# A decoder layer on eight cores: moving the second batch of input loads from between bias strips 8 and 9 to behind strip 15

## The chip, the cores and the metric

The kernel runs on the eight cores of one Trainium2 chip. Each core has five engines with queues of their own: TensorE (PE; its weight loads are listed apart as PEld), VectorE (DVE), ScalarE (ACT), GpSimd (POOL) and SyncE (SP), which here does nothing but issue transfers. The metric is the device time of the slowest core, in microseconds.

## The reference, cut to what matters

There are four sequences of 512 rows and 256 channels. Three blocks follow each other, each with a layer norm and a residual:

```
x = x + attention(layernorm(x))        # 16 heads of width 16, relative position bias, softmax over 512 keys
x = x + mlstm(layernorm(x), ctx, ctx)  # 4 heads of width 64, decays from two gates, RMS norm with a scale
x = x + moe(layernorm(x))              # one attention head, then 8 experts 256 -> 1024 -> 256, all of them weighted
```

In the attention, `scores = q k^T / 4 + bias[h, q, k]`, where the bias depends on the head and on `k - q` alone (32 buckets).

## The kernel before

Two cores share a sequence. Both compute the first two blocks for all 512 rows, and each computes the expert layer for its own 256 rows.

**The attention goes by units.** There are 16 heads with four tiles of 128 query rows each, so 64 units, u = 4 h + t, in this order on every engine: PE multiplies q by k (L444) for unit u, DVE adds the bias and takes the row maximum (L591), POOL subtracts the maximum (L314), PE turns the tile around (L455) four units later, ACT exponentiates two tiles at once (L347). Four heads make a group; six units into the next group, PE starts to multiply the group's probabilities by the values, in each of four successive units (L467). Here u36 means the bias step of head 9, tile 0.

**Three kinds of data come by DMA while the units run.** (1) For each group a *stack*, the q and k of its four heads spread over partitions (`q_stack`, `k_stack`): six transfers of 128 KB, two slots. `load_stack` for groups 2 and 3 waits until PE has made the scores of the group that used the slot before (`scored` at 16 and 32). (2) For each head a *strip* of 448 KB (`strip`), the bias lines of that head for 128 query rows, read from a scratch tensor in DRAM; eight slots. `load_strip(h)` for h of 8 and more waits until DVE is done with head h - 8 (`maxed`). (3) What the later blocks need: `load_second` issues ten small inputs (`half_is` to `w_gate`, L730), the context rows `lin_v` in four transfers (L732) and the 768 KB of `w_ffn` (L734), 15 transfers in all.

All of these are issued by SP, one after the other, in the order in which `sync` is written. SP's queue stands still at a wait, with all that is written behind it.

**Who waits for the second batch.** After the 64 units POOL waits for all ten small inputs before `rms_row` (L897); PE waits for `lin_v` before the products with the decayed scores (L1136) and for `w_ffn` before it folds weights (L1187); behind the whole attention part SP issues the expert weights `w_raw` (L884), 2 MB each, three at once, as soon as `maxed` reaches 64, and ACT starts to split the first of them at L974.

PE starts the scores of unit u only when DVE has taken u - 3 out of the PSUM bank (`maxed`), so a DVE that waits for a strip stops PE three units later.

Of the kernel before, what the change touches and what calls it, by code (L numbers as in the profile page):

```python
# [60 lines left out]
def build_layer(nc, x, ctx_in, ctx_cols, own, w_qkv_t, w_proj_t, b_proj, rel_table, onehot,  # L61
# [3 lines left out]
    with ExitStack() as whole:  # L65
        shared = Shared(nc, whole, ctx_in, ctx_cols, own, gate_w, gate_bias, rms_scale, w_ffn, w_key, b_query, bv_cols, ffn_rows,
                        wg, bg, b1, b2)

        attention = attention_part(nc, whole, shared, x, w_qkv_t, w_proj_t, b_proj, rel_table, onehot, bias_dram,
                                   qk_dram)  # L70
        mixing = mixing_part(nc, whole, shared, w_exp, out)
# [28 lines left out]
def attention_part(nc, sems, s, x, w_qkv_t, w_proj_t, b_proj, rel_table, onehot, bias_dram, qk_dram):  # L100
# [6 lines left out]
    with ExitStack() as ctx:  # L107
# [92 lines left out]
        def load_stack(engine, which, g):  # L200

            stack, high_rows, low_rows = ((q_stack, 0, 2 * HD), (k_stack, HD, 0))[which]
            if g == 0:
                engine.wait_ge(hi_stored[which], 16)
            else:
                engine.wait_ge(qk_stored[which][g], 32)
            high, low = (qk_dram[which, part, g].rearrange("(h d) n -> d h n", d=HD) for part in range(2))
            if g < 2:
                engine.wait_ge(stack_zero, 2 * g + which + 1)
            if g >= 2:  # L210

                engine.wait_ge(scored, GROUP * TT * (g - 1))
            for at in (high_rows, high_rows + HD):
                engine.dma_start(stack[at:at + HD, g % 2].bitcast(F32), high).then_inc(stacks_loaded[g % 2], 16)  # L214
            if g == 0:
                engine.wait_ge(qk_stored[which][g], 16)
            engine.dma_start(stack[low_rows:low_rows + HD, g % 2].bitcast(F32), low) \
                .then_inc(stacks_loaded[g % 2], 16)

        def sync(sp):  # L220
            for t in range(TT):
                sp.dma_start(x_in[:, t, :], x[t * P:(t + 1) * P, :]).then_inc(x_loaded[t], 16)
            sp.dma_start(biased[0:BUCKETS, 0, 0:HEADS], rel_table).then_inc(table_loads, 16)
            sp.dma_start(biased[0:BUCKETS, 1:3, :], onehot).then_inc(table_loads, 16)
            sp.dma_start(w_qkv[:], w_qkv_t.rearrange("(c p) n -> p c n", p=P)).then_inc(qkv_loaded, 16)
            for to, of in ((w_proj[:], w_proj_t.rearrange("(c p) n -> p c n", p=P)), (b_row[:], b_proj)):
                sp.dma_start(to, of).then_inc(setup_loads, 16)
            s.load_first(sp)

            def load_strip(h):  # L230

                if h >= STRIPS:
                    sp.wait_ge(s.maxed, TT * (h - STRIPS + 1))
                sp.dma_start(strip[:, h % STRIPS, :], bass.AP(tensor=bias_dram, offset=h * 2 * SEQ,
                                                             ap=[[1, P], [1, STRIP]])).then_inc(strip_loaded[h % STRIPS], 16)

            def store_halves(which, g):

                m, rows_of = 2 * (g // 2) + which, slice((g % 2) * GROUP * HD, (g % 2 + 1) * GROUP * HD)
                sp.wait_ge(lo_done, m + 1)  # L240
                for i in range(2):
                    sp.dma_start(qk_dram[which, i, g], qk_half[rows_of, m, i].bitcast(F32)) \
                        .then_inc(qk_stored[which][g], 16)

            def store_first(which):

                for i, (done, stored) in enumerate(((hi_done, hi_stored[which]), (lo_done, qk_stored[which][0]))):
                    sp.wait_ge(done, which + 1)
                    sp.dma_start(qk_dram[which, i, 0], qk_half[0:GROUP * HD, which, i].bitcast(F32)) \
                        .then_inc(stored, 16)  # L250

            def load_first_strip(columns, loaded):
                sp.dma_start(strip[:, 0, columns], bass.AP(tensor=bias_dram, offset=columns.start,
                                                           ap=[[1, P], [1, columns.stop - columns.start]])) \
                    .then_inc(loaded, 16)

            store_first(0)

            sp.wait_ge(bias_stored, 16)
            load_first_strip(slice(STRIP - SEQ, STRIP), first_strip_end)  # L260
            store_first(1)
            load_stack(sp, 0, 0)
            load_stack(sp, 1, 0)
            load_first_strip(slice(0, STRIP - SEQ), strip_loaded[0])
            load_strip(1)
            for which in range(2):
                store_halves(which, 1)
            load_strip(2)
            load_strip(3)
            for which in range(2):  # L270
                load_stack(sp, which, 1)
            for g in range(2, GROUPS):
                load_strip(g + 2)
                for which in range(2):
                    store_halves(which, g)
            load_strip(6)
            load_strip(7)
            for which in range(2):
                load_stack(sp, which, 2)
            load_strip(8)  # L280
            s.load_second(sp)
            for h in range(9, 12):
                load_strip(h)
            for which in range(2):
                load_stack(sp, which, 3)
            for h in range(12, HEADS):
                load_strip(h)

        def gpsimd(pool):
            pool.memset(ident[:], 0.0).then_inc(setup_pool, 1)  # L290
            pool.memset(flip[:], 0.0).then_inc(setup_pool, 1)
            pool.wait_ge(setup_pool, 2)
            pool.affine_select(out=ident[:], in_=ident[:], compare_op=ALU.not_equal, fill=1.0, base=0,
                               pattern=[[-1, P]], channel_multiplier=1).then_inc(setup_pool, 1)
            pool.affine_select(out=flip[:], in_=flip[:], compare_op=ALU.not_equal, fill=1.0, base=-(P - 1),
                               pattern=[[1, P]], channel_multiplier=1).then_inc(setup_pool, 1)
            pool.memset(eps[:], LN_EPS).then_inc(setup_pool, 1)
            pool.memset(values[:], 0.0).then_inc(setup_pool, 1)
            pool.wait_ge(setup_pool, 6)
            pool.memset(values[:, :, :, HD:HD + 1], 1.0).then_inc(setup_pool, 1)  # L300

            pool.wait_ge(ln_out, TT)
            for slot in range(2):
                for stack in (q_stack, k_stack):
                    pool.memset(stack[:, slot].bitcast(F32), 0.0).then_inc(stack_zero, 1)
            s.constants(pool)
            pool.wait_ge(setup_loads, 16 * 2)
            for t in range(TT):
                pool.wait_ge(x_loaded[t], 16)
                pool.tensor_tensor(x2[:, t, :], x_in[:, t, :], b_row[:], ALU.add).then_inc(s.x_biased, 1)  # L310
            for u in range(UNITS):

                pool.wait_ge(s.maxed, u + 1)
                pool.tensor_scalar(biased[:, u % RING, :], biased[:, u % RING, :], -1.0,  # L314
                                   row_max[:, u % RING:u % RING + 1],
                                   ALU.mult, ALU.add).then_inc(shifted, 1)
# [241 lines left out]
        def vector(dve):  # L558
# [73 lines left out]
            for step in range(END):  # L632
                at_step(step)
            last_group()
        return sync, gpsimd, scalar, tensor, vector


# [1000 lines left out]
```

## Time and profile before

| what | us |
|---|---|
| median of three runs | 269.41 |
| the three runs | 269.36, 269.41, 272.06 |
| the profiled execution | 268.01 |
| its span, slowest core (core 7) | 266.3 |
| spans of cores 0 to 7 | 258.8, 263.3, 252.2, 264.5, 265.6, 260.5, 261.4, 266.3 |

The profile is of one execution, on core 7 unless another is named; times count from the first instruction of that core. The 1.7 us between span and time lie outside what the trace shows.

### The profile page before, as it was taken

How to read it: one execution, taken by the hardware profiler on the slowest of the kernel's cores; microseconds unless marked ns; L12 is line 12 of the kernel's file. 1: busy time of each engine (PE TensorE's matmuls, PEld its weight loads, DVE VectorE, ACT ScalarE, POOL GpSimd, SP SyncE). 2: the span in 40 equal slices, each digit the busy share in tenths (PEclk: the TensorE clock that was granted, in tenths of full speed). 3: DMA queues.
4: the chain of work that ended last, by engine and by line, in shares of the span. 5: the costliest groups of instructions: out<-in, count | busy, mean ns of one | idle time of the engine just before them, and what ended most of it. 6: DMA issues, size and time to landing. Idle time of an engine off the chain costs nothing.

```text
span 266.3 us, 4675 instructions; the slowest of 8 cores (252.2 to 266.3 us)
## 1 busy us (share of the span) xinstructions
PE 241.0 (90%) x1670; PEld 198.4 (75%) x1670; DVE 171.5 (64%) x437; ACT 153.6 (58%) x310; POOL 73.3 (28%) x121
## 2 busy tenths in 40 slices
PE   6793697998099999999999899999999999999995
PEld 6342586476047658777679775899999999999995
DVE  3331396375037845695689875588878888788742
ACT  1434055456015646172554433597999999999852
POOL 4694386565056845000333240000000000000000
PEclk9898599999959999995999999999999999999999
DMA  6858999999997002998500000004352826000001
GB/s 122 247 84 157 224 196 272 167 181 202 259 194 255 2 2 101 308 318 308 229 2 1 0 2 0 0 2 148 169 201 118 315 44 276 1 2 1 0 2 39
DMA packets 12631, 34.30 MB, mean 129 GB/s; under 512 B 4616, under 2 KB 6160, under 8 KB 11584
## 3 DMA queue, kind: packets, MB, share of 16 engines
q1 hardware_dynamic: 12576, 33.94, 46.8%
q8 instruction: 13, 0.21, 0.3%
q14 instruction: 10, 0.08, 0.1%
q10 hardware_dynamic: 32, 0.07, 0.1%
HBM read 31.58 MB, written 2.42 MB: 128 GB/s over the span
## 4 chain that ended last, share of the span: by engine, by line
PE 67%; DMA 15%; DVE 6%; issue 5%; SPq 4%; ACT 2%; DVEq 0%; POOL 0%
PE ps L1274 17%; PE ps L1289 17%; DMA k_stack<-scratch_qk 7%; PE ps L455 7%; DMA scratch_qk<-qk_half 5%; PE ps L444 4%; PE ps L1109 3%; PE ps L467 3%; DMA w_qkv<-in_w_qkv_t 3%; PE ps L1136 2%; SPq L214 1%; PE ps L1254 1%; PE ps L495 1%; PE ps L1211 1%; PE ps L411 1%
## 5 line engine op out<-in xcount | busy, mean ns | idle before, releaser
L591 DVE CUSTOM_DVE_ANT_0 biased<-ps,strip 128x512 f32<-128x512 f32 x64 | 42.0, 690 | 38.1 <-PE ps L444 24.4
L1274 PE MATMUL ps<-x_half,w_half 128*128 128x256 f32 x384 | 56.0, 282 | 0.5 <-ACT x_half L1042 0.5
L347 ACT ACTIVATE probs<-ps 128x1024 f32<-128x1024 f32 x32 | 32.7, 1025 | 38.2 <-PE ps L455 38.2
L314 POOL TENSOR_SCALAR biased<-biased,row_max 128x512 f32<-128x512 f32 x64 | 43.4, 693 | 36.8 <-DVE row_max L591 36.7
L1274 PEld LDWEIGHTS ps<-x_half,w_half 128*128 128x128 f32 x384 | 49.8, 188 | 0.7 <-ACT x_half L1042 0.7
L1289 PE MATMUL ps<-w_half,h_hi 128*128 128x256 f32 x256 | 48.4, 281 | 0.0
L444 PE MATMUL ps<-k_stack,q_stack 128*128 128x512 f32 x64 | 32.5, 517 | 16.1 <-DMA k_stack<-scratch_qk 9.1
L1395 DVE TENSOR_TENSOR w_half<-w_raw,w_half 128x512 fp32r<-128x512 f32 x64 | 43.6, 689 | 0.9
L1289 PEld LDWEIGHTS ps<-w_half,h_hi 128*128 128x128 f32 x256 | 39.2, 188 | 0.6 <-issue 0.3
L1540 DVE TENSOR_TENSOR h_lo<-ctxT,h_hi 128x256 fp32r<-128x256 f32 x64 | 27.2, 424 | 19.3 <-ACT h_hi L1055 18.4
L455 PE MATMUL ps<-flip,biased 128*128 128x128 f32 x256 | 39.4, 280 | 0.0
L455 PEld LDWEIGHTS ps<-flip,biased 128*128 128x128 f32 x256 | 32.9, 145 | 4.8 <-issue 0.7
L1289 PE MATMUL ps<-w_half,h_lo 128*128 128x256 f32 x128 | 35.9, 281 | 0.0
L1052 ACT ACTIVATE ctxT<-ps,bias 128x256 f32<-128x256 f32 x64 | 30.5, 477 | 8.6 <-PE ps L1274 5.6
L1065 ACT ACTIVATE w_half<-w_raw 128x512 fp32r<-128x512 f32 x56 | 35.4, 633 | 0.0
L444 PEld LDWEIGHTS ps<-k_stack,q_stack 128*128 128x128 f32 x64 | 13.0, 205 | 28.5 <-DVE row_max L591 14.6
L1055 ACT ACTIVATE h_hi<-ps,bias 128x256 fp32r<-128x256 f32 x64 | 30.1, 470 | 0.0
L1289 PEld LDWEIGHTS ps<-w_half,h_lo 128*128 128x128 f32 x128 | 24.1, 188 | 0.0
L467 PE MATMUL ps<-probs,values 128*32 128x512 f32 x96 | 13.9, 652 | 0.0
L905 POOL TENSOR_SCALAR_AFFINE_SELECT area<-area 128x128 f32<-128x128 f32 x16 | 4.8, 309 | 26.3 <-ACT area L956 26.1
L1109 PE MATMUL ps<-m_xnT,k_pad 128*128 128x512 f32 (+3 forms) x32 | 11.2, 481 | 0.1
L1136 PEld LDWEIGHTS ps<-lin_v,area 128*128 128x128 f32 x80 | 9.4, 192 | 0.2
(203 smaller groups left out, 280.0 us busy)
## 6 DMA issues: line engine op xcount, KB each, us to landing
w_raw<-in_w_exp SPq DMA_DIRECT2D x8, 2048.0 KB, 8.2
strip<-scratch_bias SPq DMA_DIRECT2D x15, 448.0 KB, 10.1
scratch_qk<-qk_half SPq DMA_DIRECT2D x16, 128.0 KB, 7.3
q_stack<-scratch_qk SPq DMA_DIRECT2D x12, 128.0 KB, 8.3
k_stack<-scratch_qk SPq DMA_DIRECT2D x12, 128.0 KB, 8.9
w_qkv<-in_w_qkv_t SPq DMA_DIRECT2D x1, 768.0 KB, 7.4
w_ffn<-in_w_ffn SPq DMA_DIRECT2D x1, 768.0 KB, 6.5
x_in<-in_x SPq DMA_DIRECT2D x4, 128.0 KB, 2.9
```

Source lines behind the costliest of these rows:

```text
L314: pool.tensor_scalar(biased[:, u % RING, :], biased[:, u % RING, :], -1.0, row_max[:, u % RING:u % RING + 1], ALU.mult, ALU.add).then_inc( ...
L347: act.activation(probs[:, h % PROB_HEADS, :, t * P:(t + 2) * P].rearrange("p k (a q) -> p a k q", a=2), ps[:, bank:bank + 2, :].rearrange( ...
L444: pe.matmul(ps[:, SCORE_BANKS[step % len(SCORE_BANKS)], :], q_stack[:, g % 2, h % GROUP, t * P:(t + 1) * P], k_stack[:, g % 2, h % GROUP, ...
L455: mm = pe.transpose(ps[:, TURN_BANKS[u % 4], k * P:(k + 1) * P], biased[:, u % RING, k * P:(k + 1) * P], flip[:])
L591: dve.tensor_tensor_reduce(out=biased[:, step % RING, :], in0=ps[:, SCORE_BANKS[step % len(SCORE_BANKS)], :], in1=strip[:, h % STRIPS, at: ...
L1052: act.activation(hidden[:, n % HR, :], ps[:, n % ZR, 0:OWN], ACT.Relu, bias=bias).then_inc(hid_done, 1)
L1055: act.activation(h_hi[:, n % HR, :], ps[:, n % ZR, 0:OWN], ACT.Relu, bias=bias).then_inc(hi_done, 1)
L1065: act.activation(w_half[:, e % 2, 0, i, at], w_raw[:, e % RAW, i, at], ACT.Copy).then_inc(w_hi_done, 1)
L1274: mm = pe.matmul(ps[:, n % ZR, 0:OWN], w_half[:, e % 2, wh, 0, c * HID + k * P:c * HID + (k + 1) * P], x_half[:, xh, c, :], start=(i == 0 ...
L1289: mm = pe.matmul(ps[:, 4 + 2 * (e % 2) + i, 0:CH], rhs[:, n % HR, i * P:(i + 1) * P], w_half[:, e % 2, wh, 1, k * CH:(k + 1) * CH], start= ...
L1395: dve.tensor_tensor(w_half[:, e % 2, 1, i, at], w_raw[:, e % RAW, i, at], w_half[:, e % 2, 0, i, at].bitcast(F32), ALU.subtract).then_inc( ...
L1540: dve.tensor_tensor(h_lo[:, n % HR, :], hidden[:, n % HR, :], h_hi[:, n % HR, :].bitcast(F32), ALU.subtract).then_inc(lo_done, 1)
```

## The change

`load_second` is called behind the last strip and no longer behind strip 8. Nothing else is changed; the lines behind the edit move up by one, so that L730 is L729 after it and L884 is L883.

```diff
             load_strip(7)
             for which in range(2):
                 load_stack(sp, which, 2)
-            load_strip(8)
-            s.load_second(sp)
-            for h in range(9, 12):
+            for h in range(8, 12):
                 load_strip(h)
             for which in range(2):
                 load_stack(sp, which, 3)
             for h in range(12, HEADS):
                 load_strip(h)
+            s.load_second(sp)
```

On SP's queue before, this is the end of the second batch and what stands behind it: strips 9 to 11 and the first transfers of the stack of group 3.

```order
L730 DMA b_rows<-in_b 8x256
L730 DMA w_gate<-in_wg 128x16
L732 DMA lin_v<-in_ctx_in 128x4x64 x4
L734 DMA w_ffn<-in_w_ffn 128x1536
L234 DMA strip<-scratch_bias 128x896 x3
L214 DMA q_stack<-scratch_qk 16x4x512 x2
L217 DMA q_stack<-scratch_qk 16x4x512
```

Now the strips 8 to 11 stand in one row right behind the stack of group 2, and the stack of group 3 right behind them.

```order
L214 DMA k_stack<-scratch_qk 16x4x512 x2
L217 DMA k_stack<-scratch_qk 16x4x512
L234 DMA strip<-scratch_bias 128x896 x4
L214 DMA q_stack<-scratch_qk 16x4x512 x2
L217 DMA q_stack<-scratch_qk 16x4x512
```

So strips 9 to 11 have moved up past 15 transfers. Further down on the same queue, the second batch now stands between strips 12 to 15 and the expert weights:

```order
L234 DMA strip<-scratch_bias 128x896 x4
L729 DMA half_is<-in_own 128x2
L729 DMA b_query<-in_b_query 128x2
L729 DMA w_key<-in_w_key 128x514
L729 DMA bv_cols<-in_bv_cols 128x256
L729 DMA out_row<-in_ffn_rows 128x256
L729 DMA bg_row<-in_bg 128x8
L729 DMA rms_row<-in_rms_scale 128x64
L729 DMA bias<-in_b 128x64
```

Behind these come its remaining rows (`b2_rows`, `w_gate`, `lin_v`, `w_ffn`) and then `w_raw`; the second batch has moved past three strips, the stack of group 3 and four more strips. The order on the other engines is as before.

## Rows read from the trace of the kernel before

**Rows 1.** The page's head: span, and which core it is.
```profile
span 266.3 us, 4675 instructions; the slowest of 8 cores (252.2 to 266.3 us)
```

**Rows 2.** Chain that ended last, from 58 to 95 us: start, length, what.
```profile
65.58 7.06 issue
```

**Rows 3.** DVE in order of time: start, length, operation; in brackets, idle before it.
```profile
62.30 0.69 DVE L591 CUSTOM_DVE_ANT_0 biased<-ps,strip 128x512 f32<-128x512 f32 x1 [1.33 <-DMA strip<-scratch_bias]
...
72.64 0.69 DVE L591 CUSTOM_DVE_ANT_0 biased<-ps,strip 128x512 f32<-128x512 f32 x1 [7.81 <-issue]
...
87.06 0.68 DVE L591 CUSTOM_DVE_ANT_0 biased<-ps,strip 128x512 f32<-128x512 f32 x1
...
101.73 0.69 DVE L591 CUSTOM_DVE_ANT_0 biased<-ps,strip 128x512 f32<-128x512 f32 x1
```

**Rows 4.** SP's queue in order of time: start, time spent issuing, line, transfer.
```profile
49.41 0.64 SPq L234 DMA_DIRECT2D strip<-scratch_bias  x1
50.09 0.69 SPq L730 DMA_DIRECT2D half_is<-in_own  x1
...
63.51 0.60 SPq L734 DMA_DIRECT2D w_ffn<-in_w_ffn  x1
64.16 1.84 SPq L234 DMA_DIRECT2D strip<-scratch_bias  x3
66.09 1.52 SPq L214 DMA_DIRECT2D q_stack<-scratch_qk  x2
...
102.46 115.58 SPq L884 DMA_DIRECT2D w_raw<-in_w_exp  x8
```

**Rows 5.** Transfers issued at 49.41, 63.51, 64.16, 65.4, 69.17, 71.5, 102.46: last column, us to landing.
```profile
strip<-scratch_bias SPq DMA_DIRECT2D x1, 448.0 KB, 12.8
w_ffn<-in_w_ffn SPq DMA_DIRECT2D x1, 768.0 KB, 6.5
strip<-scratch_bias SPq DMA_DIRECT2D x1, 448.0 KB, 8.4
strip<-scratch_bias SPq DMA_DIRECT2D x1, 448.0 KB, 10.5
k_stack<-scratch_qk SPq DMA_DIRECT2D x1, 128.0 KB, 12.7
strip<-scratch_bias SPq DMA_DIRECT2D x1, 448.0 KB, 14.8
w_raw<-in_w_exp SPq DMA_DIRECT2D x1, 2048.0 KB, 10.2
```

**Rows 6.** Packets of the DMA engines in 58 to 60 us and in 62 to 64 us.
```profile
DMA packets 163, 0.37 MB, mean 186 GB/s; under 512 B 50, under 2 KB 50, under 8 KB 162
...
DMA packets 1682, 0.44 MB, mean 219 GB/s; under 512 B 1605, under 2 KB 1675, under 8 KB 1681
```

**Rows 7.** PE in order of time: scores of u31, u39 and u48.
```profile
59.12 0.48 PE L444 MATMUL ps<-k_stack,q_stack 128*128 128x512 f32 x1
...
73.39 0.79 PE L444 MATMUL ps<-k_stack,q_stack 128*128 128x512 f32 x1 [6.39 <-DVE row_max L591]
...
85.97 0.48 PE L444 MATMUL ps<-k_stack,q_stack 128*128 128x512 f32 x1
```

**Rows 8.** Busy time by engine from 72 to 84 us; then granted TensorE clock, DMA share, GB/s.
```profile
72.00:84.00 12.00, 10.61 (x57) 5.55 (x58) 5.91 (x18) 3.51 (x4) 5.26 (x8) 0.72 1.00 268
```

**Rows 9.** POOL and ACT in order of time: first users of the second batch and of w_raw.
```profile
103.19 0.38 POOL L897 TENSOR_SCALAR rms_row<-rms_row 128x64 f32<-128x64 f32 x1
...
114.94 1.65 ACT L974 ACTIVATE w_half<-w_raw 128x512 fp32r<-128x512 f32 x3
```

**Rows 10.** Span and clock of core 4, and its DVE at u32 and u63.
```profile
core 4: 265.6 us, clock 0.948
...
62.80 0.69 DVE L591 CUSTOM_DVE_ANT_0 biased<-ps,strip 128x512 f32<-128x512 f32 x1 [1.93 <-PE ps L455]
...
101.23 0.69 DVE L591 CUSTOM_DVE_ANT_0 biased<-ps,strip 128x512 f32<-128x512 f32 x1
```

## The prediction

> **What bounds the kernel now.** I read the chain of waits first, for stretches in which no engine works, then the engine that waits there, then the queue that feeds it. The span is 266.3 us [rows 1], the time of this execution 268.0. The chain's last 90 us are TensorE at work on the experts, which this change doesn't touch. In the attention it shows one long hole: 7.06 us from 65.58 on in which nothing runs [rows 2]. DVE's rows tell what it is. Between the bias steps u35 and u36 it stands still for 7.81 us [rows 3], and the only thing that u36 waits for and that is new is strip 9, the first strip of head 9. The label "issue" says merely that the profile found no releaser; the transfers give it. Strip 9 was issued at 64.16 [rows 4] and took 8.4 us to land [rows 5], so it was there at 72.6, and u36 starts at 72.64.
>
> Why so late? SP issued strip 8 at 49.41 and then spent from 50.09 to 64.11 on the 15 transfers of the second batch [rows 4], none of which anybody uses before 103.19, when POOL reaches `rms_row` [rows 9]. So the stall has two causes in a row: SP's own time of 14.0 us, and the time that the DMA engines need for the batch. The second is seen in the landings: strip 8 landed at 49.41 + 12.8 = 62.2, `w_ffn`, the last of the batch, at 63.51 + 6.5 = 70.0 [rows 4, 5]. That is 7.8 us of engine time, much of it for tiny packets: 1605 of 1682 packets from 62 to 64 us were under 512 B, against 50 of 163 just before [rows 6].
>
> The stall costs a little more than itself. PE waits 6.39 us for DVE and then runs at half its clock for a while: the score matmul that takes 0.48 us elsewhere takes 0.79 [rows 7], and the granted clock of the stretch from 72 to 84 us is 0.72, a mixture of the two levels [rows 8].
>
> **What the change does, part by part.**
>
> Strips 9 to 11 are issued right behind strip 8, about 0.6 us apart, from 50.1 to 52. No semaphore holds them: strip 11 asks for the bias steps of head 3, up to u15; the stack ahead of strip 8 asks for the score of u15 already, and one bias step takes 0.69 us [rows 3], while that stack and strip 8 take SP until 50. On the DMA engines they now stand right behind strip 8, which lands at 62.2 as before, since nothing ahead of it moved. How long a strip takes there isn't shown for this place. Two bounds from the nearest rows: strips 12 to 15 landed between 69.17 + 12.7 = 81.9 (the last stack transfer ahead of them) and 71.5 + 14.8 = 86.3, so 1.1 us each; strip 9 landed 2.6 us after `w_ffn` did [rows 4, 5]. Strip 9 then lands between 63.3 and 64.8. It is needed where the wait began, at 72.64 - 7.81 = 64.83 [rows 3]. Both ends are in time, so I take the stall to be gone, with nothing left of it. I lean on 1.1, since those strips too followed something else in a full queue. Strips 10 and 11, needed 4 and 8 units later, follow at the same pace and are hidden by the units.
>
> The stack of group 3 waits for the score of u31, which ends at 59.6 [rows 7]; SP reached it only at 66.09 and will now stand there, with strips 12 to 15 and the whole second batch behind it, until 59.6. Nobody waits for those yet. It took the engines from strip 11 (65.4 + 10.5 = 75.9) to 81.9, so 6.0 us [rows 5]. Now it follows strip 11 at 65.5 to 70.0, and lands between 71.5 and 76.0. Before, PE took it up for u48 at 85.97 [rows 7]; if 9.4 us are gained ahead of it (below), at 76.6. Strip 12 follows 1.1 to 2.6 us later, at 72.6 to 78.6, and is needed by u48 at 77.7. So a new wait is between 0 and 0.9 us; I take 0, for the pace of 1.1.
>
> Then the 16 units from u32 to u48, which took 87.06 - 62.30 = 24.76 us, go as those from u48 on do, which have the same work and no wait for a transfer: 15 steps in 101.73 - 87.06 = 14.67 us, and 0.7 for the sixteenth, 15.4 [rows 3]. Gain on core 7: **9.4 us**, 7.8 of it the stall itself and 1.6 the slow clock behind it and PE's refilling.
>
> The second batch moves to the end. SP issues strips 12 to 15 from about 63 to 66 and then the batch; at its pace of before this takes until 80, and with the 6.5 us of `w_ffn` it lands at about 86. Its first user is POOL, which now comes at 103.19 - 9.4 = 93.8; PE uses `lin_v` and `w_ffn` much later still. Cost 0, hidden by the 15 to 16 units of the last group; 7 us of cover are left. The expert weights stand behind the batch, and SP reaches them at 102.46 - 9.4 = 93.1, again 7 us after the batch has landed. The first took 10.2 us [rows 5] and landed at 112.7; ACT takes it up at 114.94 [rows 9], so 2.3 us more are spare.
>
> The Trainium skill ("DMA: Bandwidth & Descriptors", Rules for kernel authors) says to issue a transfer early, compute, and wait for it late; by that alone, moving the batch back by some 15 us is a step in the wrong direction. The rows put the price at zero as long as those 7 us last; where they don't, it is the third rival below.
>
> **The sum.** The slowest core counts, and the others gain differently. Core 4 runs from u32 at 62.80 to u63 at 101.23, 38.43 us [rows 10]; 15.4 + 14.67 = 30.1 are left, a gain of 8.4, and its 265.6 become 257.2. Core 7's 266.3 become 256.9. The other six had spans of 264.5 and less and stall at the same place, so I expect none of them to come out above these two. So the slowest core ends at 257.2, **9.1 us earlier**: 258.9 for the profiled execution. The median of the runs is 1.4 us above that execution; I take the same difference from it, 269.41 - 9.1 = **260.3**.
>
> **Rivals.**
>
> *The strips take the engines from what stands ahead of them.* If the engines shared out their time over all queued transfers, 1.3 MB of strips would delay the stack of group 2 and strip 8, which u32 waits for: three strips at 1.1 to 1.5 us, about 4 us given back at u32, 264.3. Against it: landings come in the order of issue (62.2, 70.0, 72.6, 75.9, 81.9, 86.3), and the tiny packets, queued from 50 on, are hardly seen until strip 8 is in [rows 4 to 6]. The Trainium skill ("DMA: Bandwidth & Descriptors", Queues, rings and completion order) says that completion is not in order of issue, as data descriptors carry no barrier, though each engine takes its ring in order; the landings here show no overtaking. Chance 0.08.
>
> *The wait moves to group 3.* If stack and strip 12 take 2 to 4 us longer than bounded, since all cores now read strips at the same moment, u48 waits that long and PE's clock falls again: 262.5 to 265. For it: the cover is 0 to 5 us. Against it: the queue is as full as before and has less to do ahead of it. Chance 0.07.
>
> *The second batch delays the expert weights, and the kernel gets slower.* The batch must drain later than 93.1 to touch them, later than 95.4 for ACT to notice, and for a time above that of before it must take the 9.1 us back as well and drain at about 105, 25 us after its last issue instead of 6.5. Then 272 or more. Nothing in the landings points to such a delay. Chance 0.02.
>
> *The strips aren't really issued earlier* (a semaphore, or SP held up by a full queue): 269. SP spent 0.6 us per strip in the full queue [rows 4]. Chance 0.03.
>
> **How the numbers follow.** The forecast, 260.3, has a chance of 0.80. Its own range: down to 258.6, if the runs fall like the profiled execution (268.0 - 9.4, core 7's gain); up to 262.5 with 0.9 of new wait and the spread of the runs. A measurement here can tell about 1%, 2.7 us, from no change. The range is 258.3 to 264.5, which takes in the first rival and most of the second. Faster by over 1% is the forecast with both first rivals less a little, 0.94; within 1%, 0.04; slower, 0.02.
>
> **What the changed profile would show.** Right: SP issues four strips in a row at about 50 and the batch after 65; DVE has no wait over 1 us between u35 and u36; u32 to u48 takes 15 to 16 us; PE's clock stays at 1 through the attention; the small packets appear behind 75 us, and `w_raw` goes out near 93. Wrong: u32 starting later than 63.5 (first rival), a wait at u48 (second), ACT waiting at its first `w_raw` (third). It would also be wrong if another stall, so far hidden behind this one, showed up on a core other than 7.

## The result, and the profile after

| | before | after |
|---|---|---|
| median, us | 269.40 | 260.48 |
| runs, us | 269.36 to 272.06 (4) | 259.82 to 261.11 (4) |
| profiled execution, us | 268.01 | 261.11 |
| mean over the cores of u32 to u36, us | 8.82 | 2.63 |
| mean over the cores of u32 to u48, us | 22.52 | 16.22 |
| mean over the cores of u16 to u32, us | 17.33 | 17.93 |
| start of u32, mean and latest core, us | 60.41, 62.80 | 62.15, 64.77 |

The ratio is 0.968, with a 95% interval of 0.964 to 0.972. The kernel is 8.9 us faster; 9.1 were forecast. The last four rows of the table are starts of DVE's bias steps and differences between them, read on each of the eight cores as in [rows 3, 10]. From u48 to u63 each core takes 14.67 or 14.68 us in both kernels. In some executions, whatever the kernel, one die shows a lower granted clock (about 0.86 on its slow cores, 0.94 to 0.99 on the others) and the time is some per cent longer; the experiments below give times and cores without these.

The page's head: the slowest core is now core 1 and no longer core 7.

```profile
span 259.4 us, 4675 instructions; the slowest of 8 cores (252.1 to 259.4 us)
```

DVE on core 4, at u32, u36, u48 and u63, as [rows 3, 10] before. No wait stands in front of u36 or u48. From u32 to u36 it is 2.45 us, and this number stands on six other cores too (2.44 or 2.45). From u32 to u48 it is 15.79.

```profile
62.18 0.69 DVE L590 CUSTOM_DVE_ANT_0 biased<-ps,strip 128x512 f32<-128x512 f32 x1 [1.25 <-DMA strip<-scratch_bias]
...
64.63 0.69 DVE L590 CUSTOM_DVE_ANT_0 biased<-ps,strip 128x512 f32<-128x512 f32 x1
...
77.97 0.68 DVE L590 CUSTOM_DVE_ANT_0 biased<-ps,strip 128x512 f32<-128x512 f32 x1
...
92.64 0.69 DVE L590 CUSTOM_DVE_ANT_0 biased<-ps,strip 128x512 f32<-128x512 f32 x1
```

The exception is core 1, on DVE again: u32, u35 and u36. Its u32 to u36 takes 3.92 us. What u36 waits for there is PE, not a strip.

```profile
63.78 0.69 DVE L590 CUSTOM_DVE_ANT_0 biased<-ps,strip 128x512 f32<-128x512 f32 x1 [2.62 <-DMA strip<-scratch_bias]
...
66.42 0.69 DVE L590 CUSTOM_DVE_ANT_0 biased<-ps,strip 128x512 f32<-128x512 f32 x1 [0.58 <-PE ps L443]
67.70 0.69 DVE L590 CUSTOM_DVE_ANT_0 biased<-ps,strip 128x512 f32<-128x512 f32 x1 [0.58 <-PE ps L443]
```

PE on core 1 shows why: it had waited 2.66 us for the stack of group 2, and then ran at half its clock, 0.78 us for a score in place of 0.48, as in [rows 7].

```profile
62.89 0.51 PE L443 MATMUL ps<-k_stack,q_stack 128*128 128x512 f32 x1 [2.66 <-DMA k_stack<-scratch_qk]
...
64.33 0.78 PE L443 MATMUL ps<-k_stack,q_stack 128*128 128x512 f32 x1
```

Two windows of core 1, columns as in [rows 8]: the granted clock behind that wait is 0.72, and in the stretch of [rows 8] it is now 1.00.

```profile
63.00:69.00 6.00, 6.00 (x32) 5.17 (x33) 3.99 (x11) 2.20 (x3) 3.25 (x5) 0.72 1.10 188
72.00:84.00 12.00, 12.00 (x90) 8.81 (x87) 8.42 (x25) 6.70 (x8) 7.54 (x12) 1.00 0.96 238
```

SP's queue on core 1, as [rows 4]: four strips at once at 51, the stack of group 3 held until 59.87, the second batch from 65.99 to 84.4, the expert weights at 96.97.

```profile
51.02 4.11 SPq L234 DMA_DIRECT2D strip<-scratch_bias  x4
59.87 0.79 SPq L214 DMA_DIRECT2D q_stack<-scratch_qk  x2
...
63.82 2.12 SPq L234 DMA_DIRECT2D strip<-scratch_bias  x4
65.99 0.62 SPq L729 DMA_DIRECT2D half_is<-in_own  x1
...
83.80 0.60 SPq L733 DMA_DIRECT2D w_ffn<-in_w_ffn  x1
96.97 1.28 SPq L883 DMA_DIRECT2D w_raw<-in_w_exp  x3
```

Landings on core 1, as [rows 5]: strip 8 issued at 51.02, and `w_ffn` issued at 83.80. The batch was in at 89.7, 7.3 us before SP came to `w_raw`; 7 were forecast.

```profile
strip<-scratch_bias SPq DMA_DIRECT2D x1, 448.0 KB, 12.6
...
w_ffn<-in_w_ffn SPq DMA_DIRECT2D x1, 768.0 KB, 5.9
```

The packets of core 1, as [rows 6], from 62 to 64 and from 82 to 84 us: the tiny ones have gone from the stretch in which strip 9 is wanted to one in which nobody waits.

```profile
DMA packets 236, 0.72 MB, mean 359 GB/s; under 512 B 28, under 2 KB 28, under 8 KB 236
...
DMA packets 1168, 0.31 MB, mean 154 GB/s; under 512 B 1108, under 2 KB 1160, under 8 KB 1168
```

The first users of the batch and of `w_raw`, on POOL and ACT of core 1, as [rows 9]: neither waits for its data.

```profile
97.71 0.38 POOL L896 TENSOR_SCALAR rms_row<-rms_row 128x64 f32<-128x64 f32 x1
...
109.45 1.65 ACT L973 ACTIVATE w_half<-w_raw 128x512 fp32r<-128x512 f32 x3
```

### The profile page after: what moved, and what is told of

Read it like the earlier page. It is cut to its first block, busy times and chain, and to the rows that moved or that the text cites. A ratio compares the mean times of both kernels' runs of the same rounds, so it can differ in the third digit from the quotient of the medians.

```text
span 259.4 us, 4675 instructions; the slowest of 8 cores (252.1 to 259.4 us)
## 1 busy us (share of the span) xinstructions
PE 238.2 (92%) x1670; PEld 196.8 (76%) x1670; DVE 171.8 (66%) x437; ACT 153.8 (59%) x310; POOL 73.5 (28%) x121
## 4 chain that ended last, share of the span: by engine, by line
PE 65%; DMA 16%; DVE 8%; SPq 4%; ACT 3%; issue 2%; DVEq 0%; POOL 0%; ACTq 0%
PE ps L1273 18%; PE ps L1288 17%; DMA k_stack<-scratch_qk 8%; PE ps L454 7%; DMA scratch_qk<-qk_half 5%; PE ps L443 4%; PE ps L466 3%; DMA w_qkv<-in_w_qkv_t 3%; PE ps L410 2%; SPq L214 2%; PE ps L1108 2%; PE ps L1135 2%; ACT w_half L973 2%; PE ps L1253 1%; PE ps L494 1%
## 5 line engine op out<-in xcount | busy, mean ns | idle before, releaser
L466 PE MATMUL ps<-probs,values 128*32 128x512 f32 x96 | 12.8, 605 | 0.0
L1108 PE MATMUL ps<-m_xnT,k_pad 128*128 128x512 f32 (+3 forms) x32 | 10.1, 442 | 0.1
L410 PE MATMUL ps<-xnT,w_qkv 128*128 128x512 f32 x16 | 9.6, 764 | 0.4 <-DMA w_qkv<-in_w_qkv_t 0.4
## 6 DMA issues: line engine op xcount, KB each, us to landing
strip<-scratch_bias SPq DMA_DIRECT2D x15, 448.0 KB, 12.6
```

## The experiments

The first four kernels ran on one chip, the other four on a second. The kernel before was run again beside them: 265.41 to 269.32 us on the first chip, where the single 265.41 makes the intervals wide, and 268.86 to 272.38 on the second.

**What made the stall: SP's time or the engines' time?** In the kernel before both stood between strips 8 and 9. Three kernels put back a part of them, with the rest behind strip 15.

The first puts back issues alone: 30 transfers of 8 bytes, next to nothing for the DMA engines. (The cuts of code here leave out the buffer and semaphore of these transfers, a wait for them at the end of the queue, and the call of `load_second` behind strip 15.)

```diff
             load_strip(8)
+            for i in range(30):
+                sp.dma_start(s.pad[0:1, 2 * i:2 * i + 2], s.own[0:1, :]).then_inc(s.pad_loads, 16)
             for h in range(9, 12):
                 load_strip(h)
```

> The changed order (second batch last), with 30 one-row transfers of 8 bytes put between strips 8 and 9: they take about 14 us of SyncE's time, as the second batch did there, and next to nothing of the DMA engines'. Both theory (strip 9 lands at the later of two limits, SyncE's issue and the engines' backlog): strip 9 is issued near 64, the engines have run dry since strip 8 (62.2), it lands some 4 to 5 us after its issue; a stall of 3 to 4 us at u36 where before had 7.8, time 264 to 266. Issue theory (only SyncE's time counts): the stall and the time of before, 268 to 270. Engine theory (only the backlog counts): no stall, 260 to 261.

Measured: 261.91 and 263.24 us, between what the engine theory and the theory of both expected; the ratio to the kernel before is 0.979, its interval 0.964 to 0.994. Core 7, SP's queue: the 30 issues took 12.0 us, so strip 9 went out at 58.16. That is 6 us earlier than in [rows 4], but this execution was ahead of the other there: u32 came at 57.75 and not at 62.30. Reckoned from the moment at which u36 is due, 2.44 us behind u32, or at 64.83 in the kernel before, the strip went out 2.0 us ahead and not 0.7.

```profile
45.33 0.77 SPq L234 DMA_DIRECT2D strip<-scratch_bias  x1
46.14 11.97 SPq L282 DMA_DIRECT2D pad<-in_own  x30
58.16 1.30 SPq L234 DMA_DIRECT2D strip<-scratch_bias  x3
```

The busy share of its DMA engines from 44.5 to 64 us, in 40 slices of 0.49 us: they had run dry before 58, and went on when the strips came.

```profile
DMA  7949389999999999999988654200019098889999
```

So strip 9 landed 5.4 us after its issue, not 8.4 as in [rows 5], and u36 waited 3.40 us, where the kernel before waited 7.81.

```profile
strip<-scratch_bias SPq DMA_DIRECT2D x1, 448.0 KB, 5.4
...
63.68 0.69 DVE L594 CUSTOM_DVE_ANT_0 biased<-ps,strip 128x512 f32<-128x512 f32 x1 [3.40 <-issue]
```

Over cores 0 to 7, u36 came late by 2.8, 2.0, 0, 1.8, 0, 3.4, 0 and 3.5 us (what u32 to u36 takes above 2.44), 1.7 on average against 6.4 before. From u32 to u48 it is 16.78 us on average, against 16.22 after the change and 22.52 before: a part of the lateness is made up by u48, since DVE waits for PE in these units anyway, for 4.8 us between u39 and u46 on a core without a stall. SP's time alone, at 12.0 of its 14.0 us, makes a quarter of the lateness (1.7 / 6.4) and a tenth of the loss that is left at u48 ((16.78 - 16.22) / (22.52 - 16.22) = 0.09); on the worst core it makes under half of the stall.

The second kernel puts back the ten small inputs, whose packets are tiny; the third the context rows and `w_ffn`. Both rest on `load_second` cut in two; the definitions are left out here.

```diff
             load_strip(8)
+            s.load_small(sp)        # the third kernel: s.load_rows(sp), lin_v and w_ffn
             for h in range(9, 12):
                 load_strip(h)
...
-            s.load_second(sp)
+            s.load_rows(sp)         # the third kernel: s.load_small(sp)
```

> Only the ten small inputs stay between strips 8 and 9; context rows and w_ffn go last. SyncE spends 8.4 us on them, so strip 9 is issued near 58.5, ahead of strip 8's landing at 62.2. Both and engine theory: only the engines' time for the ten (0.6 MB, some 780 of the small packets) counts, 2 to 2.5 us; time 262 to 263.5. Issue theory: 8.4 of 14.0 us of issue bring 8.4/14.0 of the loss, 265 to 266.

Measured: 263.36 us in one execution. In the profile, of cores 2 to 7, core 3 alone lost time (u32 to u48 in 21.95 us) and five did not (15.79 to 16.00), though u36 came 0.7 to 1.4 us late on three of them. On core 3, SP issued strip 9 at 55.91; the strip landed near 70, behind the small inputs, and DVE stood still 5.95 us before u36, where 2 to 2.5 were expected. The time fits what was expected; with one execution it decides little.

> Only the context rows and w_ffn stay between strips 8 and 9; the ten small inputs go last. SyncE spends 5.5 us on the five transfers, strip 9 is issued near 55.6, long before strip 8 has landed. Both and engine theory: the engines' time for them (1.3 MB, some 2050 of the small packets) counts in full, 5 to 6 us of stall; time 265 to 267. Issue theory: 5.5 of 14.0 us bring 3.5 us of loss, 264, or none, 260.5, as strip 9 goes out before strip 8 is in.

Measured: 266.01 us, one execution; u32 to u48 18.86 us on average. Core 7, SP's queue and then DVE at u36: five issues took SP 13.2 us (49.57 to 62.75), where 5.5 were expected, and nearly as long as the 15 of before.

```profile
49.57 8.06 SPq L735 DMA_DIRECT2D lin_v<-in_ctx_in  x4
57.68 5.07 SPq L737 DMA_DIRECT2D w_ffn<-in_w_ffn  x1
62.79 1.79 SPq L234 DMA_DIRECT2D strip<-scratch_bias  x3
```

```profile
71.63 0.69 DVE L592 CUSTOM_DVE_ANT_0 biased<-ps,strip 128x512 f32<-128x512 f32 x1 [5.05 <-issue]
```

So SP's time is not a price per issue. The 30 issues above took 0.40 us each; here the issue of `w_ffn` takes 5.07 us, and in [rows 4] the same issue took 0.60. I read the long ones as SP waiting for room in a full queue; the trace doesn't name what an issue waits for. By 0.40 us each, an estimate from the first kernel, the 15 issues of before would make 6.0 of SP's 14.0 us. What I had called two causes in a row is then in good part one: the engines' backlog, which SP's issue time shows on the way in and the landing on the way out.

**Does the batch do harm wherever something due stands behind it?** The fourth kernel leaves the four strips in a row and puts the batch between them and the stack of group 3.

```diff
             for h in range(8, 12):
                 load_strip(h)
+            s.load_second(sp)
             for which in range(2):
                 load_stack(sp, which, 3)
             for h in range(12, HEADS):
                 load_strip(h)
-            s.load_second(sp)
```

> The whole second batch between strip 11 and the stack of group 3. Theory (what stands behind the batch on the queue is late when its cover is under the batch's 7.8 us): no stall at u36, but the stack of group 3 is issued at 66 as before and lands near 80 to 81, needed at 76.5: a wait of 3 to 5 us at u48 and a slow clock behind it; 264 to 266. Rival (it was strip 9 alone that mattered, any place behind it is as good): 260 to 261.

Measured: 265.82, 265.28 and 265.21 us; ratio 0.990, interval 0.979 to 1.000. On cores 2 to 7, u32 to u36 takes 2.44 to 2.46 us again, but u48 now waits on all six, for 0.90 to 4.82 us. On core 5 the stack goes out at 67.10 and strip 12 behind it; SP and DVE of that core:

```profile
49.64 2.90 SPq L234 DMA_DIRECT2D strip<-scratch_bias  x4
...
66.39 0.60 SPq L733 DMA_DIRECT2D w_ffn<-in_w_ffn  x1
67.10 0.84 SPq L214 DMA_DIRECT2D q_stack<-scratch_qk  x2
```

```profile
82.83 0.69 DVE L590 CUSTOM_DVE_ANT_0 biased<-ps,strip 128x512 f32<-128x512 f32 x1 [4.82 <-DMA strip<-scratch_bias]
```

The stall has moved by twelve units. It costs about half of the gain (265.28 us, between 269.32 for the kernel before on that chip and 260.48), and the interval just reaches 1. I take the units before u48 to hide the rest of the batch; that is not measured apart.

**Did the four strips delay what stands ahead of them?** In the profiled execution u32 came later than before on average. Both kernels were run again on a second chip.

> The kernel before once more, for its trace beside the next one's on the same chip. A stall of 4 to 8 us at u36 on most cores, as before.

> The changed kernel once more. Theory (only what stands behind the batch gains; what stands ahead of strip 9 keeps its pace): u16 to u32 as long as in the kernel before, within 0.5 us in the mean over the cores, and u32 to u48 at 16 to 16.5. Rival (the strips 9 to 11 take engine time from strip 8 and the stack of group 2): u16 to u32 longer by 1 us or more. Time 260 to 261.5.

Measured: the kernel before 268.79 (its median there, over 11 runs, is 270.31), the changed one 262.07 to 263.34; ratio 0.973, interval 0.968 to 0.977. Means over the cores:

| | u16 to u32 | u32 | latest u32 | u32 to u48 |
|---|---|---|---|---|
| before, first | 17.33 | 60.41 | 62.80 | 22.52 |
| before, again | 17.27 | 60.78 | 64.20 | 22.51 |
| after, first | 17.93 | 62.15 | 64.77 | 16.22 |
| after, again | 16.80 | 59.40 | 65.49 | 15.98 |

The stretch ahead of u32 is 0.6 us longer in the first pair and 0.5 shorter in the second, and in the next kernel, which has the four strips in a row as well, it is 16.99: no delay by the strips is to be seen on average, let alone the 4 us of the first rival. u32 itself moves by a few us from one execution to the next, in both kernels alike.

**How much cover does the batch have?** The seventh kernel moves it on, behind the first three expert loads.

```diff
             for e in range(EXPERTS):
                 load_expert(e)
+                if e == RAW - 1:
+                    s.load_second(sp)
```

> The second batch goes out behind the first three expert loads (6 MB) and no longer ahead of them, some 28 us later still. Theory (a load costs nothing as long as it lands before its first user): the small inputs land near 115 to 118, POOL's first mask is near 119; the context rows near 121, PE needs them near 121.5; so 260.5, up to 263 where a core misses by a little. Rival (issue early: each delay of the batch costs): 264 and more.

Measured: 264.70 to 268.26, median 266.43 us, 3.5 slower than the changed kernel on the same chip (262.93); ratio 0.986, interval 0.981 to 0.992. The attention is as after the change (15.98 us from u32 to u48), so the loss lies behind it. Core 1, SP's queue: behind 6 MB of expert weights it needs 7.11 us for one issue of 32 KB (`bias`).

```profile
91.71 1.28 SPq L882 DMA_DIRECT2D w_raw<-in_w_exp  x3
...
97.39 4.27 SPq L728 DMA_DIRECT2D rms_row<-in_rms_scale  x1
101.70 7.11 SPq L728 DMA_DIRECT2D bias<-in_b  x1
...
118.20 0.60 SPq L732 DMA_DIRECT2D w_ffn<-in_w_ffn  x1
```

POOL and then DVE on the same core, and PE's products with `lin_v`, 20 of them at a low clock and then 20 at the full one:

```profile
119.24 0.38 POOL L897 TENSOR_SCALAR rms_row<-rms_row 128x64 f32<-128x64 f32 x1 [26.77 <-DMA w_gate<-in_wg]
...
120.12 1.69 DVE L1359 SCALAR_TENSOR_TENSOR area<-ps,area 128x512 f32<-128x512 f32 x4 [2.48 <-POOL area L905]
```

```profile
122.36 4.18 PE L1136 MATMUL ps<-lin_v,area 128*128 128x65 f32 x20
...
130.57 2.34 PE L1136 MATMUL ps<-lin_v,area 128*128 128x65 f32 x20
```

POOL waits 26.77 us for the batch, and only 2.48 of them reach DVE; PE waits 2.37 behind DVE. Then PE's granted clock is 0.56 to 0.59 from 122 to 130 us. By the same three groups of matmuls later on, that slow stretch costs 3.45 us, more than the wait before it: 4.18 + 1.20 + 3.44 against 2.34 + 0.71 + 2.32. From u63 to the end it is 166.07 us on average, but the loss is on three cores, 170.32 on core 1, 167.41 on 3 and 168.69 on 5, the only ones with such a slow stretch there; the other five take 163.8 to 164.8, and before and after the change it is 163.1 to 164.6 on every core.

This is not the third rival, in which the batch delays the expert weights: here the weights delay the batch. That rival stays untried, as the batch was in 7.3 us before the weights went out. What the kernel does show is that the cover was far longer than the 7 us that I had counted to POOL's own turn. POOL waits 23 to 27 us on every core, and on five of them next to nothing is lost. After the change, core 1, POOL comes to `rms_row` at 97.71 and then waits 22.91 us for ACT before its next work; that wait hides the batch.

**Can more be had in the same way?** After the change u32 still waits for strip 8 on some cores (2.62 us on core 1 above). Between strips 5 and 6 stand four stores of group 3's q and k, which nobody reads before the stack of group 3. The eighth kernel moves them behind strip 9. (The loop that held these stores is written out there; left out here.)

```diff
             for which in range(2):
                 load_stack(sp, which, 2)
-            for h in range(8, 12):
+            for h in range(8, 10):
+                load_strip(h)
+            for which in range(2):
+                store_halves(which, 3)
+            for h in range(10, 12):
                 load_strip(h)
```

> The changed kernel with the four stores of group 3's q and k (512 KB) moved from between strips 5 and 6 to between strips 9 and 10. Theory (up to strip 8 the attention goes at the pace of the DMA queue, so what isn't needed there should stand behind it): u24 and u32 come about 2 us earlier, no new wait at u48, 258 to 259. Rival (the wait moves: the stack of group 3 waits for its stores): u48 waits 1 to 3 us, 260 to 261.5.

Measured: 257.87 to 260.17, median 259.13 us; ratio 0.960, interval 0.956 to 0.964. Each of these five runs is faster than the fastest of the changed kernel on that chip (262.07). u16 to u32 takes 16.09 us on average in place of 16.80, and u32 to u48 is 15.91 or 15.92 on all eight cores. u32 does not come 2 us earlier, as I had expected: its mean is 60.20 against 59.40, but its latest core is at 62.31 and not at 65.49. Over the executions, the mean span of the cores is 254.8 us against 256.5, and that of the slowest core 257.3 against 261.0. So about half of the gain is that the cores have come closer together. The page's head, then SP of core 4, its slowest:

```profile
span 256.1 us, 4675 instructions; the slowest of 8 cores (251.9 to 256.1 us)
```

```profile
39.40 1.87 SPq L234 DMA_DIRECT2D strip<-scratch_bias  x3
...
49.27 0.90 SPq L234 DMA_DIRECT2D strip<-scratch_bias  x2
50.22 4.06 SPq L242 DMA_DIRECT2D scratch_qk<-qk_half  x4
54.32 1.34 SPq L234 DMA_DIRECT2D strip<-scratch_bias  x2
61.38 0.79 SPq L214 DMA_DIRECT2D q_stack<-scratch_qk  x2
```

DVE on the same core, what stands before u32, then u32 and u48:

```profile
61.69 0.25 DVE L608 RECIPROCAL r_sum<-ps 128x16 f32<-128x16 f32 x1
61.97 0.42 DVE L610 TENSOR_TENSOR xn<-ps,r_sum 128x256 f32<-128x256 f32 x1
62.31 0.68 DVE L594 CUSTOM_DVE_ANT_0 biased<-ps,strip 128x512 f32<-128x512 f32 x1
...
78.23 0.68 DVE L594 CUSTOM_DVE_ANT_0 biased<-ps,strip 128x512 f32<-128x512 f32 x1
```

At u32 and u48 of this core, as of all others here, DVE waits for nothing. It is the fastest version of this study.

## Why the prediction was right or wrong, point by point

**The stall is gone.** This held on all cores: behind u32, no transfer ends a wait of DVE up to u48. The step behind it held as well, four strips in one go near 50, and strip 9 in time.

**Its cause was told too simply.** I named two causes in a row, SP's 14.0 us and the engines' 7.8. The first experiment shows that SP's time by itself, 12.0 of the 14.0 us, leaves 0 to 3.5 us of stall; the third, that SP's time is in good part the engines' backlog itself (13.2 us for five issues). The sum didn't depend on it, as the change removes both.

**The 16 units from u32 to u48** took 15.8 to 16.1 us on seven cores and 17.8 on core 1; I had 15.4. The term that is too small is the sixteenth step: I took 0.7 for it, and on the way into a new group DVE has more to do than a bias step, a reciprocal (0.25 us) and a product (0.42) of the attention's normalisation. From u32 to u48 with no wait for a transfer it is 15.92 (the eighth kernel, all cores), so the last step is 15.92 - 14.67 = 1.25.

**The 1.6 us for the slow clock and the refilling** measured 1.0 on core 7: 24.76 - 15.92 = 8.84, less the stall of 7.81. It shows as more waiting for PE: before u40, u41, u42 and u46 DVE waited 2.50, 1.80, 1.16 and 0.41 us, 5.87 in all, and without a stall, from u39 to u46, it is 4.84.

**The slowest core.** I expected 257.2 on core 4; it had 256.2, and core 1 came out above it, with 259.4, which I had excluded. Two things make the 3.2 us between them, with 0.4 given back behind u63: u32 came 1.6 us later on core 1 (63.78 against 62.18), and the wait for the stack of group 2 with the slow clock behind it took 2.0 more (17.79 against 15.79). So two signs of the prediction went against it: TensorE's clock did not stay at 1 through the attention on this core (0.72), and another loss showed up on a core other than 7. I had held u32 fixed, and it isn't: its latest core was between 62.80 and 65.49 in four executions. Nor does my mark of the first rival hold, u32 later than 63.5: the changed kernel passes it on three cores (64.77 on the latest), but the kernel before does as well, at 64.20.

**From the execution to the median.** I added 1.4 us for the profiled execution. In the run after, the profiled execution was the slowest of its four, 0.6 above the median. That the result came within 0.2 us of the forecast is therefore partly luck: spans 2.2 us longer than forecast (259.4 against 257.2), and 2.0 less from that execution to the median (-0.6 against +1.4).

**The stack of group 3 and strip 12** were in time; no u48 waits for them. A wait of that kind, the second rival, is what the fourth kernel shows when the batch stands ahead of them.

**The batch at the end costs nothing**, with 7.3 us left ahead of `w_raw`; 7 were forecast. The Trainium skill ("DMA: Bandwidth & Descriptors", Rules for kernel authors) says to issue early and wait late. Here both sides of it can be seen: issued 27 to 34 us later still (65.99 to 93.03 for its first transfer, 83.80 to 118.20 for its last, core 1), the batch costs 3.5 us; early on a queue that others share, it cost 8.9 in the first pair of runs.

**Landings in the order of issue**, which I held against the first rival, is nearly so. After the change, on core 4, the first `q_stack` transfers of group 3, issued from 59.65 on, landed 4.4 and 5.5 us later, near 64.1 and 65.5, before strip 11, issued at 51.5, which landed 18.0 us later, near 69.5. That agrees with the Trainium skill ("DMA: Bandwidth & Descriptors", Queues, rings and completion order), by which completion need not follow the order of issue. The rival fell all the same, by the second pair of runs.

**Left open.** The gain was 8.9 us in the first pair of runs and 7.4 in the second (270.31 - 262.93); I don't know why. Nor is it shown why the cores differ so much when a part of the batch is put back: in the third kernel the stall is about 5 us on cores 0, 3, 5 and 7, and 2.8 or less on the others. And the times of the second and third kernels rest on one execution each.

## What to carry to other kernels

Where one queue feeds everything, sort it by first use: ask of each transfer who waits behind it, and how long the engines need for it, not how long its issue takes. Where an issue takes well above its usual time, suspect a full queue, and look for the backlog. Once one such transfer has been moved, look for the next in front of a due load; here the four stores gave 3.8 us more (262.93 to 259.13).

## What the runs showed of the hardware

- SP's time per issue is no constant: 0.40 us for each of 30 transfers into a queue that was running dry (first kernel), 0.60 us for `w_ffn` of 768 KB in the kernel before and 5.07 us in the third, and 7.11 us for one of 32 KB behind 6 MB of expert weights (seventh).
- A strip of 448 KB lands 5.4 us after its issue on engines that had run dry (first kernel, core 7), and 12.6 in the full queue (after the change, core 1).
- The ten small inputs and the rows behind them are tiny packets: with 1108 of 1168 packets under 512 B the engines moved 154 GB/s in 82 to 84 us at a busy share of 0.71, with 28 of 236 it was 359 GB/s in 62 to 64 us at 0.97 (after the change, core 1). The share of tiny packets alone doesn't set the rate: in [rows 6] the stretch with more of them moved more, 219 against 186 GB/s.
- A wait of 2.66 us of PE was followed by a granted clock of 0.72 over the next 6 us, a mixture of 1.2 and 2.4 GHz (after the change, core 1), and one of 2.37 us by 0.56 to 0.59 over 8 us (seventh kernel, core 1); in the eighth kernel, without a wait for a transfer at u32 or behind it, u32 to u48 took the same 15.92 us on every core.
